# Batch 1's scan started at the end of the first feed-forward block, with batch 0's norms, q, k, v beside its first states

## What was changed

Batch 1's scan loops are written flat, over m = 0 to 31 (chunk 2 has 0 to 15, chunk 3 has 16 to 31). Before, halves 2 and 3 were turned, and q, k, v of the first half made, ahead of the scan. Now turning half 2 and the first q, k, v stand beside state 0 on TensorE, turning half 3 beside state 1, and the second q, k, v beside state 2; ScalarE's copies out of PSUM follow at states 0 to 3. Key tiles begin at states 3, 7, 11, 14, 18, 21, 25, 28; before, they began at 0, 4, 8, ... 28. The projection of chunk 2's y moves from state 19 to 21. GpSimd no longer copies each key tile into `kstat`; TensorE loads it from k directly. GpSimd still does the norms of halves 2 and 3 ahead of its first product. VectorE's moments of a half (their second part) wait for the last norm of the same half of the sequence, no longer for the norm just before. Two declarations of `kstat` and its semaphore are left out below.

```diff
@@ -108,6 +108,15 @@
 HT = TILES // 2
 
 
+KEY = (3, 7, 11, 14, 18, 21, 25, 28)
+PROJECT = 21
+
+
+def key_tile_at(m, after):
+
+    return KEY.index(m - after) if m - after in KEY else None
+
+
 NORM_PARTS = 3
 for _p in range(NORM_PARTS):
     BESIDE[26].append(("half_norm", 0, _p))
...
@@ -492,14 +499,6 @@
                     g.tensor_tensor(dbu[:, SLOTS - 1, :], b_rows[:, i, :], du[:, b, 1, c * CH:(c + 1) * CH], ALU.mult)\
                         .then_inc(pool_dbu_ready, 1)
 
-            def key_tile(J, col, first):
-
-                if not first:
-                    pool.wait_ge(scores_ready, J)
-                if not isinstance(J, int):
-                    pool.nop(nofuse=True)
-                g.tensor_copy(kstat[:, :], kT(0)[:, bass.ds(col, P)]).then_inc(kstat_ready, 1)
-
             def add_b2(g_):
                     i = HALVES.index(GROUPS[g_])
                     xh = half_of(*GROUPS[g_][1:])
@@ -532,21 +531,10 @@
             add_b2(1)
             normalise(2)
             normalise(3)
-            pool.wait_ge(side_copied, DONE["qkv", (0, 1)])
-            key_tile(0, 0, True)
-            for q in range(NCH, 2 * NCH):
-                def tile(i, first):
-                    J = i + (q - NCH) * NPT
-                    for r in range(NPT):
-                        products(q, i, r)
-                        if first == "last" and q > NCH and r % 2 == 0:
-                            normalise(4 + r // 2)
-                        if r == 1 and not (q == 2 * NCH - 1 and first == "last"):
-                            key_tile(J + 1, i * P + ((q - NCH) * NPT * P + P), False)
-                tile(0, "first")
-                for i in range(1, NST // NPT - 1):
-                    tile(i, "")
-                tile(NST // NPT - 1, "last")
+            for m in range(2 * NST):
+                products(NCH + m // NST, m % NST // NPT, m % NPT)
+                if m in (28, 30):
+                    normalise(m // 2 - 10)
             for g_, following in ((2, ()), (3, (6,)), (4, (7,)), (5, (8, 9, 10)), (6, (11,)), (7, ())):
                 add_b2(g_)
                 for i in following:
@@ -742,32 +730,30 @@
             silu_sin_tables()
             ffn((0, 1), aside)
             exp_tables()
-            half_turned(2)
-            qkv_copies(0, 0)
-            half_turned(3)
             act.wait_ge(out_read, 2)
-
-            for q in range(NCH, 2 * NCH):
-                act.wait_ge(du_ready, q + 1)
-
-                def tile(i, first, first_tile, out_copy=False):
-                    J = i + (q - NCH) * NPT
-                    for r in range(NPT):
-                        decays(q, i, r)
-                        if r == 2:
-                            probabilities(J, 0, SIDE, 0 if first else 1)
-                        if out_copy and r == 1:
-                            mamba_out(q - 1)
-                        if first and r == 0:
-                            qkv_copies(0, 1)
-                        if q > NCH and first_tile and r == 0:
-                            last_states(q - 1)
-                        if r == 3:
-                            pT_copy(J, 0, SIDE, SIDE + 1, 0 if first else 1)
-                tile(0, q == NCH, True)
-                tile(1, False, False, q > NCH)
-                for i in range(2, NST // NPT):
-                    tile(i, False, False)
+            for m in range(2 * NST):
+                q, n = NCH + m // NST, m % NST
+                if n == 0:
+                    act.wait_ge(du_ready, q + 1)
+                decays(q, n // NPT, n % NPT)
+                if m == NST:
+                    last_states(q - 1)
+                if m == 0:
+                    half_turned(2)
+                elif m == 1:
+                    qkv_copies(0, 0)
+                elif m == 2:
+                    half_turned(3)
+                elif m == 3:
+                    qkv_copies(0, 1)
+                J = key_tile_at(m, 2)
+                if J is not None:
+                    probabilities(J, 0, SIDE, 1 if J else 0)
+                J = key_tile_at(m, 3)
+                if J is not None:
+                    pT_copy(J, 0, SIDE, SIDE + 1, 1 if J else 0)
+                if m == PROJECT + 1:
+                    mamba_out(NCH)
             silu_sin_tables()
             half_turned(4)
 
@@ -854,8 +840,9 @@
                 _, b, h = HALVES[i]
                 lo, hi = h * HT, (h + 1) * HT
                 for k in parts:
-                    if k == 1 and i:
-                        dve.wait_ge(xn_ready, 2 * BATCH + i)
+                    earlier = [j for j in range(i) if HALVES[j][2] == h]
+                    if k == 1 and earlier:
+                        dve.wait_ge(xn_ready, 2 * BATCH + earlier[-1] + 1)
                     moments_part(k, b, lo, hi)
 
             def norm_step(b, p):
@@ -1118,30 +1105,25 @@
             half_norm(3)
 
             first_drive(NCH)
-            for q in range(NCH, 2 * NCH):
-                def tile(i, first, first_tile, last):
-                    J = i + (q - NCH) * NPT
-                    for r in range(NPT):
-                        scan_state(q, NST // NPT - 1 if last else i, r)
-                        if last and q > NCH:
-                            if r == 2:
-                                add_mamba(q - 1)
-
-                            if r % 2 == 0:
-                                half_norm(4 + r // 2)
-                        if q > NCH and first_tile and r == 1:
-                            gate(q - 1)
-                        if r == 1:
-                            row_max(J, 0, SIDE)
-                        if r == 2 and not first:
-                            add_attention(J - 1, 0, SIDE + 2)
-                        if r == 3:
-                            invert_sum(J, 0, 0 if first else 1)
-                tile(0, q == NCH, True, False)
-                for i in range(1, NST // NPT - 1):
-                    tile(i, False, False, False)
-                tile(NST // NPT - 1, False, False, True)
-                if q < 2 * NCH - 1:
+            for m in range(2 * NST):
+                q, n = NCH + m // NST, m % NST
+                scan_state(q, n // NPT, n % NPT)
+                if m == NST + 1:
+                    gate(NCH)
+                if m == 30:
+                    add_mamba(NCH)
+                if m in (28, 30):
+                    half_norm(m // 2 - 10)
+                J = key_tile_at(m, 1)
+                if J is not None:
+                    row_max(J, 0, SIDE)
+                J = key_tile_at(m, 2)
+                if J:
+                    add_attention(J - 1, 0, SIDE + 2)
+                J = key_tile_at(m, 3)
+                if J is not None:
+                    invert_sum(J, 0, 1 if J else 0)
+                if m == NST - 1:
                     first_drive(q + 1)
 
             def norm_aside(i, turn0, n, j):
@@ -1417,37 +1399,35 @@
                 elif n == 2:
                     half_turn(1)
             ffn((0, 1), aside, EH * NCH)
-            half_turn(2)
-            qkv(0, 0)
-            half_turn(3)
             pe.wait_ge(q_ready, 2 * FC)
             pe.wait_ge(out_read, 2)
 
-            for q in range(NCH, 2 * NCH):
-                def tile(i, first, first_tile):
-                    J = i + (q - NCH) * NPT
-                    for r in range(NPT):
-                        scan_state(q, i, r)
-                        if r == 1 and not first:
-                            if q > NCH:
-                                pe.wait_ge(side_copied, DONE["out", NCH] if not first_tile else DONE["qkv", (0, 1)])
-                            p_v(J - 1, 0, SIDE + 2, 1)
-                        if first and r == 0:
-                            qkv(0, 1)
-                            pe.wait_ge(side_copied, DONE["qkv", (0, 1)])
-                        if r == 0:
-                            pe.wait_ge(kstat_ready, J + 1)
-                            if not first:
-                                pe.wait_ge(pT_high, J)
-                            scores(kstat[:, :], 0, SIDE)
-                        if r == 2:
-                            turn_probs(J, 0, SIDE, 0)
-                        if r == 3 and q > NCH and first_tile:
-                            project_y(q - 1)
-                tile(0, q == NCH, True)
-                for i in range(1, NST // NPT - 1):
-                    tile(i, False, False)
-                tile(NST // NPT - 1, False, False)
+            for m in range(2 * NST):
+                q, n = NCH + m // NST, m % NST
+                scan_state(q, n // NPT, n % NPT)
+                if m == 0:
+                    half_turn(2)
+                    qkv(0, 0)
+                elif m == 1:
+                    half_turn(3)
+                elif m == 2:
+                    qkv(0, 1)
+                elif m == PROJECT:
+                    project_y(NCH)
+                J = key_tile_at(m, 1)
+                if J:
+                    if m > PROJECT:
```

(13 more changed lines are left out.)

## The program it belongs to

```python
x = x + mamba(layernorm(x))     # selective scan: 256 channels x 16 states, along the sequence
x = x + ffn(layernorm(x))       # W1 (128 -> 512), sine term, relu, W2 (512 -> 128)
x = x + attention(layernorm(x)) # scores q.k, softmax over the query axis (axis=1), then attn.v
x = x + ffn(layernorm(x))

# the scan
h = exp(d_t * A) * h + (d_t * u_t) * B_t
y = sum over n of h[n] * C_t[n]
# attention
scores = einsum('bie,bje->bij', q, k) / sqrt(D)
attn = softmax(scores, axis=1)
out = einsum('bij,bie->bje', attn, v)
```

## The kernel as it stood

| what | value |
|---|---|
| device time, median of 3 runs | 483.4 us (482.59 to 484.95) |
| profiled execution, its own time | 481.76 us |
| span of the profile | 480.0 us |
| TensorE, VectorE, GpSimd, ScalarE busy | 80%, 78%, 54%, 53% of the span |
| granted TensorE clock, mean | 0.934 |
| first and last scan of batch 1 start | 223.91 us, 349.2 us |

### Its profile

How to read it: one execution, slowest core, us unless ns; L and a number is a source line. 1 busy time by engine, 2 the same in 40 slices (tenths; PEclk the granted TensorE clock), 3 DMA queues, 4 the chain that set the end, 5 groups by cost and what they waited for, 6 DMA issues and landing times. The chain is left out here.

```text
span 480.0 us, 4903 instructions
## 1 busy us (share of the span) xinstructions
PE 382.4 (80%) x1408; PEld 215.6 (45%) x1408; DVE 376.8 (78%) x649; ACT 254.6 (53%) x440; POOL 259.3 (54%) x268
## 2 busy tenths in 40 slices
PE   2959976887999665846998879987769797799785
PEld 1414322432443223633454435643347574488564
DVE  6999969977599867365999999999938984265466
ACT  2354586442566665534655554545527783443563
POOL 3828755665478794231978776777744615000430
PEclk9969988998999989788999988999979998999979
DMA  7144404250004232000122150000000000000001
GB/s 194 58 148 153 137 20 160 90 166 9 1 15 159 94 116 67 1 0 0 46 88 76 57 157 20 0 1 0 2 0 0 23 0 23 1 0 2 0 1 44
DMA packets 17915, 25.54 MB, mean 53 GB/s; under 512 B 2080, under 2 KB 7008, under 8 KB 17888
## 3 DMA queue, kind: packets, MB, share of 16 engines
q1 hardware_dynamic: 17888, 25.23, 16.8%
HBM read 23.92 MB, written 1.31 MB: 53 GB/s over the span
## 5 line engine op out<-in xcount | busy, mean ns | idle before, releaser
L487 POOL TENSOR_TENSOR prod<-hs,c_all 128x512 f32<-128x512 f32 x128 | 163.2, 1298 | 80.2 <-DVE hs L949 49.7
L1279 PE MATMUL ps<-prod,ident 128*128 128x512 f32 x256 | 130.2, 629 | 8.4 <-POOL prod L487 5.0
L650 ACT ACTIVATE ps<-delta,a_sb 128x512 f32<-128x512 f32 x128 | 88.1, 692 | 75.6 <-DVE hs L949 74.3
L932 DVE TENSOR_TENSOR dbu<-ps,du 128x512 f32<-128x512 f32 x112 | 72.1, 679 | 15.7 <-PE ps L1273 15.5
L949 DVE TENSOR_TENSOR_SCAN hs<-ps,state,dbu 128x512 f32<-128x512 f32 x64 | 78.3, 1265 | 6.0 <-issue 6.0
L949 DVE TENSOR_TENSOR_SCAN hs<-ps,dbu 128x512 f32<-128x512 f32 x64 | 74.5, 1205 | 5.8 <-issue 4.9
L1279 PEld LDWEIGHTS ps<-prod,ident 128*128 128x128 f32 x256 | 49.8, 200 | 57.4 <-issue 35.0
L441 POOL TENSOR_TENSOR rstd<-var_eps,minus_half 128x4 f32<-128x4 f32 (+1 forms) x15 | 16.6, 1106 | 97.8 <-DVE var_eps L818 93.4
L1273 PE MATMUL ps<-b,bsel 96*128 96x512 bf16 x64 | 25.8, 403 | 36.9 <-DVE dbu L932 35.1
L1340 PEld LDWEIGHTS ps<-w_sb,u 128*128 128x128 f32 x256 | 35.2, 205 | 19.8 <-DVE u L999 12.6
L1340 PE MATMUL ps<-w_sb,u 128*128 128x128 f32 x256 | 37.4, 293 | 8.0 <-DVE u L999 8.0
(11 more groups left out here) (124 smaller groups left out, 526.6 us busy)
## 6 DMA issues: line engine op xcount, KB each, us to landing
c_all<-bc_scratch SPq DMA_DIRECT2D x32, 512.0 KB, 3.7
b_rows<-bc_scratch SPq DMA_DIRECT2D x4, 1024.0 KB, 8.6
out_dram<-x_tok SPq DMA_DIRECT2D x4, 256.0 KB, 2.3
x_tok<-ttn_a_hidden_states_dram SPq DMA_DIRECT2D x2, 256.0 KB, 2.7
hs<-in_L_attn_a_conv_w_dram SPq DMA_DIRECT2D x1, 512.0 KB, 4.2
x_tok<-ttn_a_hidden_states_dram SPq DMA_DIRECT2D x1, 512.0 KB, 4.7
w_sb<-in_L_ffn_W_dram SPq DMA_DIRECT2D x2, 256.0 KB, 3.7
win_sb<-in_L_attn_a_W_in_dram SPq DMA_DIRECT2D x1, 256.0 KB, 3.1
```

Of the source, the lines that this page charges most:

```text
L487: g.tensor_tensor(prod[:, sl, :], hs[:, sl, :], c_row, ALU.mult).then_inc(prod_ready, 1)
L650: s.activation(ps[:, DA + h, :], delta[:, b, h, c * CH:(c + 1) * CH], ACT.Exp, scale=a_sb[:, h, bass.ds(i * NPT + r, 1)]).then_inc(dA_read ...
L932: v_.tensor_tensor(dbu[:, (2 * r + h) % SLOTS, :], ps[:, BB, :], du[:, b, h, c * CH:(c + 1) * CH], ALU.mult)\
L1279: mm(ps[:, YY + h, :], ident[:, :], prod[:, (2 * r + h) % SLOTS, :], start=is0(i) and r == 0, stop=True, skip_group_check=True).then_inc(y ...
```

## On the chip

Change in run time: -0.52%.

The kernel took 481.63 us as the median of 9 runs (479.1 to 482.45), beside 483.61 us for the kernel before (482.59 to 485.61). The ratio is 0.9948, with a 95% interval of 0.9928 to 0.9967. So it is faster, by about 2.5 us by the ratio (the medians differ by 1.98 us), instead of the 7.4 forecast.

The account below looks back on a forecast made before the run. VectorE was taken to pace the kernel, busy 121.90 of 127 us in batch 1's scan. An 8.4 us earlier start less 1 us for TensorE's added work gave 483.4 - 7.4 = 476.0 us, range 473.0 to 480.5.

Parts of the forecast that it names:

- The early start: Ahead of batch 1's scan: two VectorE waits, 2.02 and 6.48 us, go, so the first scan starts 8.4 us earlier.
- GpSimd off the path: First states of batch 1's scan: GpSimd finishes its norms before the second state needs its products; dropped key-tile copies are off-path.
- VectorE's own work unchanged: Batch 1's scan: VectorE does the same work, so the scan ends about as much earlier as it begins.
- I take off 1 us for that: TensorE in the scan: q, k, v ahead of state 3's B row and key tiles partly three states apart cost 1 us.
- The lowered clock: TensorE making q, k, v: 0.72 of its clock granted from 212 to 224 us, q taking 2.07 us; within the 1 us deduction.
- The strongest way to the other side: TensorE waits for GpSimd's norms and ScalarE's copies; B rows 1 us late in some ten of 32 states; about 485 us.

## Afterwards

### Why the prediction was right in direction and wrong in size

The main cause of the small outcome: the scan does start about 8 us earlier, but VectorE then waits inside it, 7.06 us in all where it waited 2.01 before, and all but 0.41 us of that on TensorE. The largest part comes where TensorE makes q, k and v of batch 0 at half clock between two B rows, the rows that VectorE needs for its drives: with these products narrowed to a fraction the stage was 3.15 us shorter between the first and the last scan. Of 8.24 us gained at the start, 5.37 were given back between the first and the last scan, so that the stage came out 2.87 us ahead and the kernel 2.5 us (ratio 0.9948).

**The early start, forecast at 8.4 us: right.** It was argued that two waits of VectorE go, 2.02 us for GpSimd's norm and 6.48 us for the first B row, and that the first scan begins once moments, two drives and a B row are through. From the last add of the feed-forward block to the first scan it took 5.42 us instead of 13.66, so 8.24 us. Neither wait is worth anything by itself. With only the moments' wait removed, VectorE's wait for the first B row grew from 6.48 to 8.82 us and the kernel took as long as before (1.0018, interval 0.9993 to 1.0044).

**GpSimd off the path, VectorE's own work unchanged: right.** VectorE was busy 376.8 us in both kernels. With the early start kept and q, k, v narrowed, GpSimd's norms stood where they stand in the changed kernel, and the waits before states 2 and 4 were gone.

**"I take off 1 us for that": the step that failed.** This was the term for TensorE's new work among the states: q, k and v at a lowered clock ahead of the B row of state 3, and key tiles partly three states apart. The place was named rightly and the size was not: it measured 5.4 us. It has two parts, which make up 5.0 of it.

- q, k and v between two B rows: 3.15 us. This much came back when they were narrowed to a fraction of their columns. The forecast looked at TensorE's busy share over the whole scan (108.68 of 127 us), which says that there is room. What counts is the time between two B rows against what VectorE still has to do. The rows of states 2 and 3 stood 7.05 us apart, and VectorE, which uses up a state in 3.4 us, waited 1.92 us; so by an estimate from these two about 5.1 us were free, since a B row is made ahead of its use. This could be estimated from the kernel before, where turning half 2 and making q, k and v took TensorE 6.29 us. Spreading the same q, k and v over six states, one by one, took the waits in the first states down to 0.64 us and the scan to 130.16 us from 131.90, with key tiles packed closer still; there k and v also met the full clock.
- The key tiles' new places, with the projection of chunk 2's y two states later: 1.8 us. With the old start and only these, the scan took 128.35 us instead of 126.53, with waits of 0.64 and 1.03 us for scores. Putting the tiles elsewhere among the same states moved the waits rather than removing them (131.43 us instead of 131.90). This part is seen in the stage alone: the whole run took as long as the kernel before (1.0002, interval 0.9986 to 1.0019), and how it divides between closeness and the low clock at the start of chunk 3 stays open.

**The lowered clock was named, and its consequence missed.** The forecast quoted 0.72 granted from 212 to 224 us and q at 2.07 us, and put them into the 1 us without working out when the B row behind them would be through. The clock had fallen in the kernel before too (0.50 from 214 to 218 us), where only the start of the scan hung on it; the early start puts a B row behind the slow products. In the changed kernel TensorE was busy for 1.04 us from 210 to 212 and for 0.10 us from 212 to 214, when the clock fell to 0.50, the lower of the two levels, 1.2 GHz. It stayed there to 222 us, and q, k and v took 5.1 us. With four useless products issued in those gaps, the clock was at 1.00 when q, k and v came; they took 2.9 us, the waits before the scan of state 2 were gone, and the kernel's ratio fell to 0.9862. So most of the 3.15 us is the low clock and the place together: at full clock, and with a start 0.8 us later, the same products in the same place cost VectorE no wait for that B row. The Trainium skill, in "TensorE: Matmul & The Clock Gate", section "What's actually happening", says that the array's clock has two states, set by how busy it has lately been; the rows here agree: from 208 to 226 us every 2 us stretch of the changed kernel shows 0.50 or 1.00, but for the two in which the clock changed (0.73 and 0.71).

**The strongest way to the other side** was B rows that come late by 1 us in some ten of 32 states, because TensorE waits for GpSimd's norms and ScalarE's copies. B rows did come late, at four places (0.48 to 1.92 us, where the kernel before had two, of 0.48 and 0.59), with three waits for scores (0.76 to 1.03 us), and that took 5 us, not 8. The reason given was not the one found: between the two B rows TensorE's one wait was 0.68 us for ScalarE's copy of the turned half, and with q, k and v narrowed, norms and copies as before, the waits were gone.

### What to carry to other kernels

When work is moved beside a loop, compare each piece not with the engine's idle share over the loop but with the time that the pacing engine can go on without the next result (about 5.1 us here for a block of 6.8), and at the clock that the engine has at that place: behind a thin stretch it ran at half speed here. A wait that vanishes ahead of a stage is a gain only as far as the stage does not take it back, so time the stage from its first step to its last as well as its start.

### What the runs showed of the hardware that was not expected

Extra products that nobody reads made the kernel faster: from a ratio of 0.9948 (0.9928 to 0.9967) to 0.9862 (0.9845 to 0.9879), each against the kernel before. In the profiled execution TensorE's granted clock was back at 1.00 from 216 us on, where it was 0.50 from 216 to 220 us without them. Such a fall is also seen where chunk 3 begins, in the kernel before as in the changed one: four sums of y took 3.62 us there before and 3.08 us after, and 1.88 us at full clock.
